# Attention in double steps: two score tiles in PSUM, rotation in SBUF, one shared bank

### What does this kernel compute?

```python
# x: (4, 1024, 128), float32
x = x + 0.5 * ffn(layernorm(x), ...)       # 64 experts, 8 per token, and a shared one
x = x + attention(layernorm(x), ...)
x = x + 0.5 * ffn(layernorm(x), ...)

def attention(x, qkv_w, qkv_b, out_w, out_b):     # 16 heads of 64
    q, k, v = split(x @ qkv_w + qkv_b)
    q, k = rope(q), rope(k)                # (t0*cos - t1*sin, t1*cos + t0*sin)
    attn = softmax(q @ k.T / 8)
    return (attn @ v) @ out_w + out_b
```

### What does the change do?

Scores alternate between two tiles of two banks. TensorE's program from step 0 on is written in double steps: maxima, scores of two steps, maxima, softmax sums, values of two steps (those of the double step before), then turn, projection and output. To free the banks, the cosine product and the sum are made in place in SBUF, and projections, turns and softmax sums share the bank `misc`; the early values and the output projection are placed in other banks. Copies on ScalarE and maxima on VectorE are moved in their programs.

```diff
-DEN_AT, DEN_COPY_AT, BACK_AT, STORE_AT, SPREAD_AT, NORM_AT = 11, 12, 14, 14, 15, 19
+DEN_AT, DEN_COPY_AT, BACK_AT, STORE_AT, SPREAD_AT, NORM_AT = 11, 11, 14, 14, 15, 20
+COPY_AT = KB + 1
...
-        st = ps("st", [P, 2, BANK])
+        st = [ps("st0", [P, 2, BANK]), ps("st1", [P, 2, BANK])]
         max_ps = ps("max", [P, 2, BANK])
-        o_ps, misc, proj, turned = ps("o_ps", [P, BANK]), ps("misc", [P, BANK]), ps("proj", [P, BANK]), ps("turned", [P, BANK])
...
+        o_ps, misc = ps("o_ps", [P, BANK]), ps("misc", [P, BANK])
...
             def raw_rows(U, j):
...
-                wait(act, add_done, q - 1)
+                wait(act, lo_done, q - 1)
...
-                nc.scalar.activation(t[:, swaps(q) % 2, 0, :], proj[:], ACT.Identity, bias=bias).then_inc(raw_done, 1)
+                nc.scalar.activation(t[:, swaps(q) % 2, 0, :], misc[:], ACT.Identity, bias=bias).then_inc(raw_done, 1)
...
-                if item_at(g - RAW_AFTER) is not None:
+                if item_at(g - RAW_AFTER) is not None and (g < 0 or g % 2 == 0):
                     raw_rows(*item_at(g - RAW_AFTER))
+                if main_at(g) is not None:
+                    exps(g)
                 if back_at(g, DEN_COPY_AT) is not None:
                     den_copy(back_at(g, DEN_COPY_AT))
-                if main_at(g) is not None:
-                    exps(g)
+                if item_at(g - RAW_AFTER) is not None and g > 0 and g % 2 == 1:
+                    raw_rows(*item_at(g - RAW_AFTER))
...
             def cos_term(U, j):
...
                 dve.wait_ge(raw_done, swaps(q) + 1)
-
-                wait(dve, hi_done, q)
-                wait(dve, lo_done, q)
-                nc.vector.tensor_tensor(turned[:], t[:, swaps(q) % 2, 0, :], rope[:, 0, half_cols(ITEM[j][1])], ALU.mult).then_inc(cos_done, 1)
+                dve.wait_ge(swapped[b], 16 * 4 * (swaps(q) // 2 + 1))
+                nc.vector.tensor_tensor(t[:, b, 0, :], t[:, b, 0, :], rope[:, 0, half_cols(ITEM[j][1])], ALU.mult).then_inc(cos_done, 1)
...
-                nc.vector.tensor_tensor(turned[:], turned[:], t[:, swaps(q) % 2, 1, :], ALU.add).then_inc(add_done, 1)
+                b = swaps(q) % 2
+                nc.vector.tensor_tensor(t[:, b, 0, :], t[:, b, 0, :], t[:, b, 1, :], ALU.add).then_inc(add_done, 1)
...
+                if g >= 0 and pair_at(g) is not None:
+                    pair_max(*pair_at(g))
                 if item_at(g - LOW_AFTER) is not None:
                     low_part(*item_at(g - LOW_AFTER))
...
-                if pair_at(g) is not None:
+                if g < 0 and pair_at(g) is not None:
                     pair_max(*pair_at(g))
...
             def scores(g):
...
-                wait(pe, exp_done, g)
+                wait(pe, exp_done, g - 1)
+                out = st[g % 2]
...
+            for g in range(0, KB * UNITS + 1, 2):
+                both = (g, g + 1)
+
+                if pair_at(g) is not None:
+                    max_scores(*pair_at(g))
+                for step in both:
+                    if main_at(step) is not None:
+                        scores(step)
+                if pair_at(g + 1) is not None:
+                    max_scores(*pair_at(g + 1))
+
+                for step in both:
+                    if back_at(step, DEN_AT) is not None:
+                        denominators(back_at(step, DEN_AT))
+                if g == KB * UNITS:
+                    denominators(UNITS - 1)
+                for step in both:
+                    if main_at(step - 2) is not None:
+                        values(step - 2)
+
+                for step in both:
+                    if step == BIAS_AT:
+                        value_bias()
+                    if unit_at(step, TURN_AT) is not None:
+                        turn_max(unit_at(step, TURN_AT))
+                    if item_at(step) is not None:
+                        project(*item_at(step))
+                    if 0 <= step - OUT_FROM < EARLY_OUT:
+                        output(step - OUT_FROM)
```

More of the change, by code:

```diff
@@ L656 @@
 FIRST, LAST = PAIRS_FROM, KB * (UNITS - 2) + NORM_AT + 1
-V_GROUPS, V_BANKS = 2 * KB, 2
+V_GROUPS, V_BANKS, V_ON_MISC = 2 * KB, 2, 5
 V_AT = {-9: 1, -8: 1, -7: 2, -6: 1, -5: 2, -4: 2, -3: 2, -2: 1}
@@ L698, in ps @@
             return ctx.enter_context(nc.psum_tensor(f"{name}_{n}", shape, F32))
-        st = ps("st", [P, 2, BANK])
+        st = [ps("st0", [P, 2, BANK]), ps("st1", [P, 2, BANK])]
         max_ps = ps("max", [P, 2, BANK])
-        o_ps, misc, proj, turned = ps("o_ps", [P, BANK]), ps("misc", [P, BANK]), ps("proj", [P, BANK]), ps("turned", [P, BANK])
[L704 to L707, removed]
+        o_ps, misc = ps("o_ps", [P, BANK]), ps("misc", [P, BANK])
+        out_ps = [max_ps[:, n // 2, n % 2 * P:(n % 2 + 1) * P] for n in range(QT)]
+        v_ps = lambda v: (o_ps if v % 2 == 0 else misc if v < V_ON_MISC else st[1][:, 1, :])[:, 0:BANK]
+        item_ps = [st[1][:, 0, :], st[1][:, 1, :], st[1][:, 0, :]]
+        exchanged_ps = [st[0][:, 0, :], st[0][:, 1, :], misc[:]]
         x_hi, x_lo = sb("x_hi", [P, SEQ], F32R), sb("x_lo", [P, SEQ], F32R)
@@ L813, in max_out @@
         def max_out(U, n):
-            return st if U == 0 and n % 2 else max_ps
+            return st[0] if U == 0 and n % 2 else max_ps
         block = ctx.enter_context(nc.Block())
@@ L954, in high_part @@
                     dst = k_hi[U % 2]
-                src = item_ps[j] if U == 0 else turned[:]
+                src = item_ps[j] if U == 0 else t[:, swaps(q) % 2, 0, :]
                 nc.scalar.activation(dst[:, cols], src, ACT.Copy).then_inc(hi_done, 1)
@@ L970, in values_out @@
                 act.wait_ge(v_done, v + 1)
-                nc.scalar.activation(vp[:, n, half_cols(half)], v_ps[v % V_BANKS], ACT.Copy).then_inc(v_act, 1)
+                nc.scalar.activation(vp[:, n, half_cols(half)], v_ps(v), ACT.Copy).then_inc(v_act, 1)
             def exps(g):
@@ L977, in exps @@
                     wait_read(act, *main_at(g - RING))
-                nc.scalar.activation(p[:, g % RING, :, :], st[:], ACT.Exp, scale=HD ** -0.5).then_inc(exp_done, 1)
+                nc.scalar.activation(p[:, g % RING, :, :], st[g % 2][:], ACT.Exp, scale=HD ** -0.5).then_inc(exp_done, 1)
             def row(U):
@@ L1024, in _ @@
                     row(unit_at(g, TURN_AT))
-                if unit_at(g, KB) is not None:
-                    out_copy(unit_at(g, KB))
+                if unit_at(g, COPY_AT) is not None:
+                    out_copy(unit_at(g, COPY_AT))
                 if item_at(g - ADD_AFTER) is not None:
@@ L1054, in add_bias @@
                 dve.wait_ge(vb_done, 1)
-                nc.vector.tensor_tensor(own, own, misc[:, 0:P].unsqueeze(1).broadcast_to([P, TILES_OWN, P]),
+                nc.vector.tensor_tensor(own, own, o_ps[:, 0:P].unsqueeze(1).broadcast_to([P, TILES_OWN, P]),
                                         ALU.add).then_inc(bias_done, 1)
@@ L1073, in cos_term @@
             def cos_term(U, j):
-                q = ITEMS * U + j
+                q, b = ITEMS * U + j, swaps(ITEMS * U + j) % 2
                 dve.wait_ge(raw_done, swaps(q) + 1)
-                wait(dve, hi_done, q)
-                wait(dve, lo_done, q)
-                nc.vector.tensor_tensor(turned[:], t[:, swaps(q) % 2, 0, :], rope[:, 0, half_cols(ITEM[j][1])], ALU.mult).then_inc(cos_done, 1)
+                dve.wait_ge(swapped[b], 16 * 4 * (swaps(q) // 2 + 1))
+                nc.vector.tensor_tensor(t[:, b, 0, :], t[:, b, 0, :], rope[:, 0, half_cols(ITEM[j][1])], ALU.mult).then_inc(cos_done, 1)
             def add_terms(U, j):
@@ L1187, in _ @@
             dve.wait_ge(bias_done, 1)
-            for n in range(TILES_OWN):
-                dve.wait_ge(outp_done, n + 1)
-                nc.vector.tensor_tensor(x_sb[:, n, :], out_ps[n][:, 0:P], x_sb[:, n, :], ALU.add)
+            for bank in range(2):
+                rows = x_sb[:, 2 * bank:2 * bank + 2, :].rearrange("p n d -> p (n d)")
+                dve.wait_ge(outp_done, 2 * bank + 2)
+                nc.vector.tensor_tensor(rows, max_ps[:, bank, 0:2 * P], rows, ALU.add)
         @block.tensor
         def _(pe):
-            misc_reads = []
+            misc_reads = [(first_sin, ITEMS)]
             def take_misc(read, count):
-                if misc_reads:
-                    pe.wait_ge(*misc_reads[-1])
+                pe.wait_ge(*misc_reads[-1])
                 misc_reads.append((read, count))
@@ L1212, in project @@
                     pe.wait_ge(w_split, U + 2)
-                wait(pe, raw_done, swaps(ITEMS * U + j))
-                if U == 1 and j == 0:
-                    pe.wait_ge(add_done, ITEMS)
+                take_misc(raw_done, swaps(ITEMS * U + j) + 1)
                 xh, xl = x_hi[:, half_cols(half)], x_lo[:, half_cols(half)]
@@ L1219, in project @@
                 hi, lo = w_hi[:, U % 2, at:at + P], w_lo[:, U % 2, at:at + P]
-                nc.tensor.matmul(proj[:], hi, xh, start=True, stop=False)
```

(43 more changed lines are left out.)

### What does the profiler show before the change?

One profiled execution on the slowest core, in us unless ns is written; L12 is line 12 of the kernel. 1 busy time (PEld: TensorE's weight loads), 2 busy tenths in 40 slices (PEclk: granted clock), 3 DMA queues, 4 the chain that ended last, 5 costly groups with the idle time before them and its releaser, 6 DMA issues. The chain is left out here.

```text
span 504.7 us, 7356 instructions; the slowest of 8 cores (497.5 to 504.7 us)
## 1 busy us (share of the span) xinstructions
PE 473.3 (94%) x2324; PEld 309.0 (61%) x2324; DVE 363.4 (72%) x610; ACT 290.2 (58%) x473; POOL 261.5 (52%) x192
## 2 busy tenths in 40 slices
PE   3998999999999879999999999999999986999996
PEld 3876788888887656644444444444355465778874
DVE  4579887777776787888787979787851275388663
ACT  2686566666665456555555555555443336967763
POOL 1428776666664322256565665647470301377663
PEclk9999999999999999999999999999999998999999
DMA  6308578777455101201131213111000118296510
GB/s 153 89 14 186 140 168 174 175 173 159 125 149 165 29 0 42 53 24 50 28 69 33 63 38 58 44 44 43 23 21 1 23 30 227 57 285 167 145 43 21
DMA packets 30646, 44.53 MB, mean 88 GB/s; under 512 B 9168, under 2 KB 20560, under 8 KB 30480
## 3 DMA queue, kind: packets, MB, share of 16 engines
q1 hardware_dynamic: 30608, 44.06, 36.2%
HBM read 37.83 MB, written 0.68 MB: 76 GB/s over the span
## 5 line engine op out<-in xcount | busy, mean ns | idle before, releaser
L303 POOL TENSOR_TENSOR ffn_h_lo<-ffn_h,ffn_h_hi 128x512 fp32r<-128x512 f32 x60 | 78.1, 1301 | 52.6 <-ACT ffn_h_hi L367 52.5
L978 ACT ACTIVATE arena<-attn_st 128x1024 f32<-128x1024 f32 x64 | 65.6, 1025 | 58.1 <-PE attn_st L1315 58.1
L1101 DVE TENSOR_REDUCE attn_mx<-attn_max 128x2 f32<-128x1024 f32 x60 | 73.1, 1219 | 31.3 <-PE attn_max L1278 31.2
L532 PE MATMUL ffn_bank<-ffn_x_hi,ffn_w_hi 128*128 128x512 f32 x192 | 77.3, 402 | 3.4 <-ACT arena L383 3.0
L533 PE MATMUL ffn_bank<-ffn_x_hi,w_lo 128*128 128x512 f32 x192 | 76.5, 398 | 0.0
L534 PE MATMUL ffn_bank<-ffn_x_lo,ffn_w_hi 128*128 128x512 f32 x192 | 75.5, 393 | 0.0
L451 DVE TENSOR_TENSOR ffn_sgc<-ffn_bank,ffn_cw_wide 128x512 f32<-128x512 f32 x72 | 49.7, 690 | 34.5 <-ACT ffn_bank L393 33.9
L367 ACT ACTIVATE ffn_h_hi<-ffn_h 128x512 fp32r<-128x512 f32 x96 | 60.1, 626 | 16.8 <-DVE ffn_h L454 15.1
L1325 PE MATMUL attn_o_ps<-arena,attn_vp 128*64 128x512 f32 x256 | 68.8, 617 | 0.0
L393 ACT ACTIVATE ffn_bank<-ffn_bank 128x512 f32<-128x512 f32 x72 | 41.9, 582 | 45.3 <-PE ffn_bank L534 44.9
L896 POOL TENSOR_TENSOR arena<-arena 128x1024 f32<-128x1024 f32 x22 | 58.7, 2670 | 9.3 <-ACT arena L978 8.9
(11 more groups left out here) (231 smaller groups left out, 887.8 us busy)
## 6 DMA issues: line engine op xcount, KB each, us to landing
ffn_cw_wide<-routing SPq DMA_DIRECT2D x72, 256.0 KB, 4.7
ffn_raw<-in_w_pairs SPq DMA_DIRECT2D x64, 192.0 KB, 7.3
arena<-arena SPq DMA_DIRECT2D x84, 64.0 KB, 2.0
attn_rden<-softmax_sums SPq DMA_DIRECT2D x14, 128.0 KB, 3.0
arena<-in_rope SPq DMA_DIRECT2D x1, 1024.0 KB, 8.5
attn_w_raw<-in_w_kq SPq DMA_DIRECT2D x7, 128.0 KB, 3.3
x_sb<-in_x SPq DMA_DIRECT2D x2, 256.0 KB, 4.1
arena<-in_w_v SPq DMA_DIRECT2D x1, 512.0 KB, 9.2
```

Source lines behind the costliest of these rows:

```text
L303: nc.gpsimd.tensor_tensor(h_lo[:, i % H_RING, :], src, h_hi[:, i % H_RING, :].bitcast(F32), ALU.subtract).then_inc(lo_done, 1)
L532: nc.tensor.matmul(out, hi, mov_hi, start=first, stop=False, **kw)
L978: nc.scalar.activation(p[:, g % RING, :, :], st[:], ACT.Exp, scale=HD ** -0.5).then_inc(exp_done, 1)
L1101: nc.vector.tensor_reduce(mx[:, qt, :, kh], max_out(U, n)[:], AX.X, ALU.max).then_inc(max_read, 1)
```

### How fast was the old version?

| what | before |
|---|---|
| median of 3 runs (lowest to highest) | 506.15 us (505.45 to 523.22) |
| profiled execution: time / span | 506.48 us / 504.7 us (cores 497.5 to 504.7) |
| busy share of the span: TensorE, VectorE, ScalarE, GpSimd | 94%, 72%, 58%, 52% |
| attention stretch 190 to 390 us: busy us of 200, same order | 197.35, 152.36, 107.30, 107.44 |
| granted TensorE clock in that stretch | 1.00 |
| exponentials (L978) | 64, mean 1025 ns |
| maxima (L1101), 128x2 from 128x1024 | 60, mean 1219 ns |
| first and last start of scores | 205.9 and 399.3 us |

### What was expected?

TensorE was taken to bound the attention stage. Gains of 10.9 us from double steps and 0.8 us from moved turns, 11.7 in all, less 4.5 us of stalls, made about 7 us: forecast 499.0 us, range 491 to 507.

### What happened to the run time?

Run time went up by 5.7%.

The kernel became slower: 534.34 us (median of 4 runs, 532.82 to 536.34) against 505.9 us, a ratio of 1.0568 with a 95% interval of 1.0519 to 1.0616. The profiled execution's slowest core has a span of 531.8 us against 504.7. In some executions the cores of one die show a lower granted clock and the time is longer; the medians given here are of all executions of a kernel, the ratios compare the undisturbed ones alone.

The account below looks back on a forecast made before the run.

Parts of the forecast that it names:

- TensorE bounds the attention stage: Attention stage: TensorE is the limit, 197 of 200 us busy at full clock, one key-block step taking 2.36 us.
- Double steps gain 0.34 us each, 10.9 us in all: TensorE's tiling changes cost 0.34 us per step; double steps pay once for two steps, gaining 32 x 0.34 = 10.9 us.
- A stall of 0.5 to 1 us per unit, 3 to 7 us in all: Next unit's first maxima come about 8.4 us after projection, keys need 8 to 9: 0.5 to 1 us stall per unit.
- Sums and splits in SBUF can meet GpSimd's: VectorE's sums and splits, now in SBUF, can meet GpSimd's; given as one reason for the 3 to 7 us stall.
- The strongest way to the other side: VectorE, blocked by swap and sine, delays most double steps' maxima 0.7 us or more: 518 us; over 2% slower, chance 0.10.

### Why was the prediction wrong?

The kernel became 5.7% slower, and the main cause is the move of the rotation from PSUM to SBUF. Before, the sum of the two rotation terms and the split into a low part each had one operand in PSUM and took 685 ns, even beside a running GpSimd operation. In place in SBUF both inputs come from SBUF, and an operation that starts while GpSimd works on SBUF stands until GpSimd is done. In the changed kernel 32 of 57 such operations started so, and every one ended 0.55 us after GpSimd's; the others took their 0.68 to 0.69 us. The mean went to 1196 ns for the sum, 1154 ns for the keys' low part and, for the cosine product, whose inputs were in SBUF already, from 885 to 1524 ns.

With the rotation alone moved and single steps kept, the kernel took 544.5 us against 506.6; with GpSimd's sums cut to an eighth of their columns as well, it took 503.5 us. In the changed kernel the same cut brought 534.3 us to 506.8. So the loss is shown from both sides. The cut also frees GpSimd for its sine products sooner, but VectorE waited for none of them: it stood idle 0.0 us before the sums, with the long sums too. What the cut does show besides is that VectorE's own softmax sums, with both inputs in SBUF in every kernel, are held in the same way: those that add to a running sum took 2197 ns before, 2091 in the changed kernel and 1363 there with the cut. Single steps with the rotation in PSUM and short sums were not run, so what the cut is worth without the moved rotation stays open.

The Trainium skill, page "SBUF — State Buffer", section "Who interferes with whom", says that a VectorE instruction with two SBUF inputs contends with a GpSimd instruction that reads SBUF, that one with at most one SBUF input outside the two-port modes does not, and that the ports they share are under an exclusive lock, where the order of issue decides who blocks. The traces agree: 0.68 us with a PSUM operand beside a GpSimd sum, up to 2.86 us with both in SBUF in the changed kernel; and in turn one of GpSimd's running sums that started behind a cosine product took 2.83 us in the kernel before, where those that met no such operation took 2.4.

Point by point:

- "TensorE bounds the attention stage": right before (197 of 200 us busy). It no longer held after: in 205 to 420 us it was busy 185 of 215 us, at a clock of 0.92.
- "Double steps gain 0.34 us each, 10.9 us in all": the size was right. An undisturbed double step took 4.40 us against 4.72. With the maxima products freed of new items and GpSimd's sums cut short, the scores ended 8 us sooner than before, with 6.6 us of waits left in that. Of the tiling changes, the Trainium skill, page "TensorEngine Tiling (Array Packing)", section "Key Properties", says that changing the mode drains TensorE; the 0.10 us that each change cost in the kernel before fits.
- "A stall of 0.5 to 1 us per unit, 3 to 7 us in all": this is the step that failed. The place was right, TensorE waited for the first half of keys of the next unit, but it waited 22.8 us for keys, 2.2 to 5.1 us in each of six units, and 5.9 us for VectorE's reads. The way from projection to rounded keys took 10.9 to 13.7 us and not 8 to 9; even with GpSimd's sums cut short it took 9.8 us or more, and in the kernel before it had taken 13.4 us, which cost nothing as the maxima came later still. "Sums and splits in SBUF can meet GpSimd's" was named and given no price of its own: the rotation's operations took 73 us of VectorE instead of 44 between 205 and 430 us, low parts of the queries included.
- The stall was looked for in one chain only. With the keys out of the way altogether the kernel still took 527.5 us, since TensorE then waited 26.2 us for VectorE to read the maxima, which stand behind the held operations in VectorE's program.
- The strongest way to the other side had VectorE delay the maxima, which is what happened, but through VectorE waiting for swap and sine, and at 518 us, still 16 us too fast. VectorE hardly waited for either (2.5 us before the cosine products, 0.0 before the sums); it was held by GpSimd's use of SBUF.
- What the clock adds was left out. Behind a wait of 5.03 us the granted clock was 0.50, the lower level of 1.2 GHz, and eight values took 3.65 us where they take 1.9 us. The mean clock of 205 to 420 us was 0.92, so some 34 us of it were at the lower level; since TensorE does half as much there, that is an estimated loss of up to 17 us. The waits before the maxima products grew by 26.5 us (28.7 against 2.2). With the gain of some 11 us taken off, the two come to up to 32 us, against the 28 us that the kernel lost.

### What carries over to other kernels?

Before an operand of VectorE is moved from PSUM to SBUF to free a bank, look at how long GpSimd works on SBUF at the same time: price each such operation at what is left of the GpSimd operation it can meet plus nearly its own length, not at its own length alone. VectorE, at 76% busy and reading out TensorE's PSUM tiles in program order, came onto the path here as soon as its operations grew, even those for something else. The freed banks brought about 0.32 us per double step here, and the operations that paid for them took about 1.2 us more per double step (an estimate from 29.5 us over 19 projected items, at three items to four double steps).

### What was not expected of the hardware?

How regular the hold is. An operation of VectorE over 128x512 that takes 0.68 us by itself ended 0.546 to 0.552 us after GpSimd's in all 32 cases between 205 and 430 us of the changed kernel, whether it had started 0.13 or 2.31 us before that end. VectorE's softmax sums over 128x1024, 1.22 us by themselves, ended 1.08 us after it. So a held operation has only some 0.13 us of its length behind it when GpSimd is done (an estimate from these lengths).

Moving the sum a step earlier in the program made it longer, 2207 ns on average, gave the keys' low part its 677 ns back, and changed the time of the kernel by 2 us: the meeting moved from one operation to the other.
